# Weighted attention values computed by ScalarE, one activation a head, instead of by VectorE

### What is the reference?

```python
q = (s @ Wq.T + bq).reshape(M, H, Dh)
kv = (s @ Wkv.T + bkv).reshape(M, H, 2 * Dh)
k, v = (kv[..., :Dh], kv[..., Dh:])
src, tgt = (edge_index[0], edge_index[1])
a = jnp.einsum('ehc,ehc->eh', q[tgt], k[src]) * scale
a_max = jax.ops.segment_max(a, tgt, num_segments=M)
ex = jnp.exp(a - a_max[tgt])
denom = jax.ops.segment_sum(ex, tgt, num_segments=M)
attn = ex / denom[tgt]
o_msg = attn[..., None] * v[src]
o = jax.ops.segment_sum(o_msg, tgt, num_segments=M)
return o.reshape(M, C) @ Wo.T + bo
```

### What does the change do?

The 128x512 product of values and weights leaves VectorE. ScalarE computes it behind its exp, as eight activations of 64 columns, each with one column of the weights as its scale. The 8 columns that sum the weights stay on VectorE. A new semaphore, cs_vw, tells TensorE and GpSimd of the end of the eighth activation; the waits move with the work.

```diff
@@ GpSimd, step_c
                     wait(eng, cv_vw, t - 3)
+                    wait(eng, cs_vw, t - 3)
                     wait(eng, c_kv[b], dma_count(t - 2, b))
                     gather(kv_rows[t % KR][:, 0:2 * D], kv, ts[:, t:t + 1], EP, c_kv[b])
@@ ScalarE, step_c
                     eng.activation(ex[b][:, :], banks[5][:, P:P + H], ACT.Exp).then_inc(cs_ex, 1)
+                    wait(eng, cs_ex, tau - 1)
+                    wait(eng, cs_carry, tau - 1)
+                    wait(eng, cp_cum, tau - 3)
+                    wait(eng, c_kv[b], dma_count(tau - 2, b))
+                    for k in range(H):
+                        last = eng.activation(vw[b][:, DH * k:DH * (k + 1)], va[(tau - 2) % KR][:, DH * k:DH * (k + 1)],
+                                              ACT.Copy, scale=ex[b][:, k:k + 1])
+                    last.then_inc(cs_vw, 1)
                 if real(tau):
                     wait(eng, cp_Td, tau + 1)
@@ TensorE, step_c
                     wait(eng, cv_vw, t + 1)
-                    wait(eng, cs_carry, t + 1)
+                    wait(eng, cs_vw, t + 1)
                     wait(eng, cv_o, t)
@@ VectorE, step_c
                     wait(eng, cp_cum, t - 1)
-                    wait(eng, cs_carry, t + 1)
                     wait(eng, c_kv[b], dma_count(t, b))
-                    eng.tensor_tensor(vw[b][:, 0:D].rearrange("p (h d) -> p h d", h=H),
-                                      va[t % KR][:, 0:D].rearrange("p (h d) -> p h d", h=H),
-                                      ex[b][:, :].unsqueeze(2).broadcast_to([P, H, DH]), ALU.mult)
                     eng.tensor_tensor(vw[b][:, D:D + H], va[t % KR][:, D:D + H], ex[b][:, :], ALU.mult).then_inc(cv_vw, 1)
```

More of the change, by code:

```diff
@@ L356, in gnn_kernel @@
         p_norm, s_norm, v_scale, s_w = (sem(n) for n in ("p_norm", "s_norm", "v_scale", "s_w"))
-        d_dk, cg_src = sem("d_dk"), sem("cg_src")
+        d_dk, cg_src, cs_vw = sem("d_dk"), sem("cg_src"), sem("cs_vw")
         c_x, c_xd, c_kv, c_out = (sems(n) for n in ("c_x", "c_xd", "c_kv", "c_out"))
```

### Where does the old version spend its time?

How to read it: one execution, slowest core, us unless ns; L and a number is a source line. 1 busy time by engine, 2 the same in 40 slices (tenths; PEclk the granted TensorE clock), 3 DMA queues, 4 the chain that set the end, 5 groups by cost and what they waited for, 6 DMA issues and landing times.

```text
span 610.6 us, 8166 instructions
## 1 busy us (share of the span) xinstructions
PE 477.2 (78%) x2265; PEld 269.1 (44%) x2265; DVE 455.5 (75%) x1241; ACT 233.9 (38%) x500; POOL 369.6 (61%) x326
## 2 busy tenths in 40 slices
PE   5759675557698648878897898846999999999971
PEld 1646343445576524434444344312454445444430
DVE  8756786658698556778767877568999999999840
ACT  0624443456365534344334434231333343334210
POOL 1687777777762266555878877657567656553210
PEclk9979859689889759999999999987999999999997
DMA  5899988568653366696776657644444344322000
GB/s 129 298 315 327 326 299 290 167 120 221 170 158 126 133 171 218 231 283 234 226 240 234 231 178 276 209 152 141 127 131 144 113 137 125 123 90 90 30 30 11
DMA packets 43948, 110.76 MB, mean 181 GB/s; under 512 B 10808, under 2 KB 11764, under 8 KB 43370
## 3 DMA queue, kind: packets, MB, share of 16 engines
q1 hardware_dynamic: 26622, 68.60, 34.0%
q0 software_dynamic: 17280, 41.63, 22.5%
HBM read 63.81 MB, written 52.02 MB: 190 GB/s over the span
## 4 chain that ended last, share of the span: by engine, by line
PE 35%; DVE 19%; DMA 11%; issue 10%; ACT 6%; POOL 5%; POOLq 0%; DVEq 0%; SPq 0%; ACTq 0%
PE bank L999 12%; PE bank L1078 8%; DMA psort_scratch<-Pt,rank_s 6%; PE bank L1018 3%; PE bank L1093 3%; ACT hs_o L785 3%; DVE st L1409 2%; DVE xg L1416 2%; DMA Pt<-psort_scratch 2%; PE bank L1010 2%; POOL skey_scratch L517 2%; DVE near L1339 1%; DVE Pt L1282 1%; ACT hs_o L805 1%; PE bank L969 1%
## 5 line engine op out<-in xcount | busy, mean ns | idle before, releaser
L999 PE MATMUL bank<-WT,hT 128*128 128x512 f16 x480 | 110.3, 380 | 9.4 <-issue 6.6
L1078 PE MATMUL bank<-WA,hs_o 128*128 128x512 f32 x160 | 74.0, 605 | 2.9 <-ACT hs_o L805 1.2
L999 PEld LDWEIGHTS bank<-WT,hT 128*128 128x128 f16 x480 | 45.8, 98 | 60.6 <-issue 9.8
L999 PE MATMUL bank<-WT,M 128*128 128x512 f16 x240 | 60.1, 404 | 1.9 <-DVE M L1364 1.5
L373 POOL TENSOR_TENSOR base<-base,bo_rot 128x1024 f32<-128x1024 f32 (+1 forms) x22 | 50.0, 2276 | 9.4 <-DMA base<-x_dram 9.1
L512 POOL DMA_INDIRECT XO<-x_dram,sx_i x20 | 22.3, 1116 | 38.9 <-DVE XO L1395 29.5
L1078 PEld LDWEIGHTS bank<-WA,hs_o 128*128 128x128 f32 x160 | 28.7, 189 | 33.4 <-issue 28.7
L969 PE MATMUL bank<-WA,M 128*128 128x128 f32 x120 | 21.1, 321 | 28.4 <-DVE Pt L1282 28.2
L517 POOL DMA_INDIRECT out_dram<-WA,drow_i x20 | 20.2, 1008 | 31.4 <-DVE WA L1512 27.1
L999 PEld LDWEIGHTS bank<-WT,M 128*128 128x128 f16 x240 | 24.8, 109 | 29.8 <-issue 7.4
L1282 DVE SCALAR_TENSOR_TENSOR Pt<-bank,ur,Dr 128x128 f32<-128x128 f32 x60 | 18.0, 382 | 24.9 <-DMA psort_scratch<-Pt,rank_s 19.5
(11 more groups left out here) (264 smaller groups left out, 1302.1 us busy)
## 6 DMA issues: line engine op xcount, KB each, us to landing
base<-x_dram SPq DMA_DIRECT2D x26, 512.0 KB, 5.2
out_dram<-base SPq DMA_DIRECT2D x26, 512.0 KB, 3.9
hs_o<-x_dram SPq DMA_DIRECT2D x13, 512.0 KB, 5.6
out_dram<-hs_o SPq DMA_DIRECT2D x13, 512.0 KB, 4.9
Pt<-psort_scratch SPq DMA_DIRECT2D x20, 256.0 KB, 3.2
x1c_scratch<-XO SPq DMA_DIRECT2D x20, 256.0 KB
kv_scratch<-xg SPq DMA_DIRECT2D x20, 256.0 KB, 3.5
kv_scratch<-vw_f SPq DMA_DIRECT2D x20, 256.0 KB, 3.1
```

The costliest lines, as they stand in the source:

```text
L999: last = eng.matmul(bank[:, :], h_parts[:, a, k * C:(k + 1) * C], w_parts[w][:, c, k, :], start=(k == 0 and i == 0), stop=(k == 3 and i == 2))
L1078: last = eng.matmul(banks[7][:, :], oT[q][:, k * C:(k + 1) * C], wo_sb[:, k, :], start=(k == 0), stop=(k == 3))
```

### How fast was the old version?

| what | value |
|---|---|
| time, median of 3 runs | 614.87 us (610.49 to 616.27) |
| the profiled execution: time, span | 612.35 us, 610.6 us |
| TensorE busy over the span | 477.2 us (78%) |
| VectorE busy | 455.5 us (75%) |
| ScalarE busy | 233.9 us (38%) |
| GpSimd busy | 369.6 us (61%) |
| exp of the weights, line 808 | 20 times, from 416.3 to 586.6 us |
| its first two | 416.33 and 429.80 us |

### Did it help?

| what | before | after |
|---|---|---|
| median of 4 runs | 613.96 us (610.49 to 616.27) | 637.21 us (636.47 to 638.68) |
| profiled span | 610.6 us | 634.9 us |
| VectorE busy | 455.5 us | 443.1 us |
| ScalarE busy | 233.9 us | 273.9 us |

The account below looks back on a forecast made before the run. The prediction took TensorE to set the pace in the attention stage, with VectorE close behind. It added 24 us for 16 tiles and about 1 us in the last tile, 25 us on 614.87 us, giving 640 us, range 629 to 652 us.

Parts of the forecast that it names:

- The eight activations delay ScalarE's reciprocal deviation by about 2.2 us a tile: On ScalarE behind the exp: eight activations, with the added wait, take about 2.2 us ahead of the next tile's standard deviation.
- The estimate of 0.31 us for one activation of 64 columns: On ScalarE: estimated from 0.364 us for 128 columns and 0.581 us for 384; eight would take 2.5 us.
- VectorE, rid of its multiply, gives back 0.68 us: On VectorE ahead of the mask: the multiply of line 1500 leaves its row, taking 0.68 us off the delay.
- a tile of the attention stage takes 1.5 us more, for 16 tiles 24 us: In the attention stage: the mask comes 2.2 - 0.68 = about 1.5 us later and TensorE waits that long; 16 tiles, 24 us.
- VectorE goes through its work in order, so a late first step makes all later ones late: On VectorE: refinement, head sums, weights and mask run in that order, so the mask comes about 1.5 us later.
- TensorE sets the pace, with no slack ahead of the product of the weighted values with the mask: In the attention stage: TensorE, busy 19.76 of 20 us, had no slack before line 1093, whose weights needed VectorE's mask.
- About 1 us more in the last tile, whose product waits for the activations: In the last tile: the product now waits for the activations themselves, adding about 1 us.

### Why was the prediction right, and where it was not?

The change made the kernel slower, 637.21 against 613.96 us, because of where it puts the activations in ScalarE's list. Eight activations behind the exp of the weights hold ScalarE for 2.02 us of each tile. The reciprocal standard deviation of the next tile stands behind them. VectorE works in order and waits for that reciprocal before it refines it, so the head sums and the mask that it makes next come late, and TensorE, which was busy 19.8 of 20 us, waits for both: 16 waits of 1.0 us and 16 of 0.2 us that were not there before. With the same activations moved behind the reciprocal deviation the kernel took 608.37 us, less than before the change. With eight activations of the same size, whose results nobody reads, put behind the exp of the kernel before, it took 652.57 us, a part of which came from a fall of TensorE's clock in five tiles. So it is the delay of the reciprocal deviation, not the values' coming late and not ScalarE's load.

The prediction gave 640 us, with 629 to 652, and forecast this road. That the sum came so near is in part luck. It added 25 us: 24 us by this road and 1 us in the last tile. The profiled difference is 24.30 us, of which this road gave 21.64; of the rest, 0.99 us lie ahead of the second exp, with the cause open, and 1.67 us behind the last one, from TensorE's clock, and the forecast had neither. Point by point:

- **The eight activations delay ScalarE's reciprocal deviation by about 2.2 us a tile.** Measured 2.0: VectorE's refinement of it began 3.16 us behind the exp, in place of 1.15. The estimate of 0.31 us for one activation of 64 columns with a scale in memory was near the measured 0.33 us; in a row, each overlaps the next, and eight took 2.02 us and not 8 x 0.33. The Trainium skill, page "ScalarE: Activation LUTs", section "What ACT_TABLE_LOAD costs", gives for one activation 186 ns and 0.833 ns a column, some 93 ns more for a pointer operand, and an overlap of some 93 ns between neighbours. An estimate from these figures is 332 ns for one of these activations and 2.0 us for eight in a row; the trace agrees, with 333 ns and 2.02 us.
- **VectorE, rid of its multiply, gives back 0.68 us.** It was 0.60 us: with VectorE's multiply kept and eight activations that nobody reads added on ScalarE, a tile at full clock took 10.73 us, and in the changed kernel 10.12 us. The multiply's own row lasted 0.68 us, but the next instruction started 0.60 us after it (519.91 and 520.51 us): the two overlapped by 0.08 us. The price of a removed instruction is its start-to-start time.
- **So a tile of the attention stage takes 1.5 us more, for 16 tiles 24 us.** Sixteen tiles it was, but 21.64 us, 1.35 us a tile. Against a tile of 8.71 us the loss is 2.01 - 0.60 = 1.41 us, and 10.12 - 8.71 = 1.41 us was measured. But the 16 tiles before took 8.77 us on the mean, as a few of them took up to 9.19 us; after the change all 16 take 10.12 or 10.13 us, so the longer tile hides what held those few.
- **VectorE goes through its work in order, so a late first step makes all later ones late.** The trace shows it: VectorE idles for 1.93 us while its head sums, whose input it had finished at 533.27 us, and its mask, neither of which depends on the deviation, could be built. The Trainium skill, page "TensorE: Matmul & The Clock Gate", section "Architectural detail: the array is 16× 32×32, not 1× 128×128", says of ScalarE and VectorE that they are "strict FIFO", and the trace agrees.
- **TensorE sets the pace, with no slack ahead of the product of the weighted values with the mask.** It had none, but it was already held: in most tiles before, 0.19 us was TensorE loading the mask late because VectorE was late. With VectorE's multiply left out, and nothing in its place, a tile took 8.52 us, in place of 8.71, and the kernel 607.29 us. The prediction saw that this load waited for the mask, but did not count it as something that the change could win.
- **About 1 us more in the last tile, whose product waits for the activations.** This step failed. The last activation ended at 611.43 us, and the product began at 614.31 us, right behind the output projection ahead of it on TensorE. With the activations moved behind the reciprocal deviation, ScalarE's list in the last tile is the same, and TensorE's clock was full: the last activation ended at 582.88 us, the product began at 584.08 us, and from the last exp to the end took 23.95 us, against 24.03 before the change. So the wait costs nothing. After the last exp the changed kernel did take 1.67 us longer, but from TensorE's clock. That projection before, in the timeline:

```profile
586.46 3.70 PE L1078 MATMUL bank<-WA,hs_o 128*128 128x512 f32 x8
```

and after:

```profile
609.09 5.38 PE L1087 MATMUL bank<-WA,hs_o 128*128 128x512 f32 x8
```

The 1.68 us between them account for the 1.67. The busy times by stretch give the granted clock of that time after the change, 0.50, which is 1.2 of 2.4 GHz; from 586.4 to 590.0 us before it was 1.00:

```profile
609.10:612.50 3.40, 3.40 (x5) 1.50 (x5) 0.55 (x3) 2.20 (x9) 0.00 (x0) 0.50 0.02 5
```

A drop of this kind is not tied to the change: the kernel without VectorE's multiply and without any of the new activations has one too, in the next output projection, which took 5.40 us, and its time behind the last exp was 25.7 us as well. What sets it off is open: TensorE's last wait ahead of the projection was 0.83 us both before the change and after it.

The first 0.99 us, up to the second exp, were not tested. The runs differ by more than that there: the second exp came at 429.80 us before the change, at 427.90 us with the activations moved behind the reciprocal deviation, and at 432.11 us with eight activations that nobody reads. TensorE's clock adds to this: between the first two exps the same twelve products of the query projection took 4.79 us before the change and 3.91 us after it.

### What carries over to other kernels?

An engine with idle time is not free at every point of its list. Before moving work onto it, look at what stands behind the new work in its list and who waits for that: here 2.0 us ahead of one result cost 1.4 us a tile, and the same 2.0 us behind that result cost nothing. Put new work behind the results that others wait for, and price both what is added and what is removed by start-to-start times.

### What did the runs show of the hardware that was not expected?

Short, repeated waits of TensorE came with a cost beyond themselves in one of two kernels. In the changed kernel TensorE waited 1.0 and 0.2 us in a tile of 10.12 us, and from 430 to 590 us the granted clock stayed at 1.00 throughout. With eight activations that nobody reads added to the kernel before, it waited 1.0 and 0.8 us in a tile of 10.73 us, and in five of 16 tiles its clock fell, to 0.61 on the mean of 4.4 us in one of them (between its two levels of 0.50 and 1.00, 1.2 and 2.4 GHz), for 1.68 us each. That the longer waits are the reason is not shown, and what decides in which tile the clock falls was not tested.
